# A decoder layer with a top-2 expert FFN: the sorted order is inverted with one-hot products and expert rows are gathered by block, with three shared blocks ahead of the experts and five behind

## The chip, the core and the metric

The kernel runs on one core of a Trainium2 chip, as one launch. The metric is device time in microseconds, from the first to the last instruction and what lies around them; lower is better. PE is TensorE, DVE VectorE, ACT ScalarE, POOL GpSimd, SP SyncE.

## The reference

Two sequences of 1024 tokens (2048 in all, D = 256) go through causal self-attention with 16 heads of 64, cross-attention to 154 context rows, and a mixture-of-experts FFN. The last part, on which the change bears, is this:

```python
h_shared = _gelu(xf @ shared_w1 + shared_b1) @ shared_w2 + shared_b2
routing = softmax(xf @ router_w + router_b)
sel_w, sel_idx = top_k(routing, 2)
sel_w = sel_w / (sum(sel_w) + 1e-09)
for e in range(8):
    y = _gelu(xf @ exp_w1[e] + exp_b1[e]) @ exp_w2[e] + exp_b2[e]
    residual = residual + combine[:, e:e + 1] * y
out = x + h_shared + residual
```

`xf` is the layernormed residual stream, 2048 rows of 256 numbers; the hidden width is 1024. All is float32, and the kernel splits most matmul operands into a high and a low part (`_hi`, `_lo`) to keep that precision.

## The kernel before, in words

**Stages.** Attention runs first, one turn for a pair of heads and a sequence, then a loop over 16 tiles of 128 tokens (`tiles(cycle, ...)`, software-pipelined) with the output product, cross-attention, third layernorm (`xn3`) and the router's logits. POOL stores each `xn3` tile in DRAM (`x3`, L734), and ACT and DVE keep it turned and split in `xT_hi`, `xT_lo`. The FFN follows, in blocks of 256 tokens (`BLK`, two tiles): eight shared blocks, which read `xT`, and `MAX_BLOCKS` = 23 expert blocks, enough for any split of the 4096 (token, choice) pairs into blocks of one expert.

**One block.** PE computes the hidden rows into `sc` (`ffn_in`, L1619, 48 matmuls), ACT applies gelu by quarters (L1366), DVE splits them (`hidden_parts`, L1086 and L1087), and PE multiplies by the second weights into `acc` (`ffn_out`, L1726, 48 matmuls). Weights come by DMA from SP as `w1_raw` and `w2_raw`; ACT makes the high part (L1306, L1358), DVE the low one (`w1_low` L961, `w2_low` L1048). DVE adds the shared result and its bias to `x_sb` (L1109, L1111), or an expert's bias, into `yb` (L1133), which SP stores in DRAM as `y_sorted`.

**Order.** After the last tile DVE picks the two experts of each token (L1034 to L1044), PE counts them with two matmuls (L1711, L1712), and DVE turns the counts into `block_expert`, the expert of each block, and `dest`, the place of each pair in the sorted order (L1053 to L1077). SP loads all of `x3` back into SBUF (L561). POOL then scatters its rows by `dest` into `x_sorted` (L747, 32 indirect DMAs of 128 rows), which SP zeroed at the start of the program (L489, 46 stores of `zero_rows`). Each expert block loads its 256 rows from there (`load_rows`, L571) into `xb`, and PE turns them (`turn_block`, L1734, in the middle of the block before it). For four shared blocks (`FIRST`) PE doesn't need `x_sorted`. PE waits for `dest_ready` ahead of the first `ffn_out`.

**End.** When the last expert result is stored, POOL gathers the two result rows of each token (L754, 32 gathers, a ring of eight tiles), beside the last four shared blocks, and DVE adds them with their weights (`combine`, L1118 and L1120). The last two tiles are combined after the last shared block. SP stores the output tile by tile, as `final_done` rises.

**Start.** POOL prepares constants (L609 to L651) one after another, and only then the low part of the first attention weights (`weights_low`, L656).

## Time and profile before

| what | us |
|---|---|
| median of 3 runs | 1357.69 (1356.84 to 1359.8) |
| profiled execution, its own time | 1361.29 |
| its span, first to last instruction | 1359.6 |
| PE busy | 1269.5 (93%) |
| DVE busy | 1035.6 (76%) |
| ACT busy | 852.3 (63%) |
| POOL busy | 501.3 (37%) |
| chain that ended last | PE 76%, DVE 8%, ACT 7% |

The profile is of one execution, whose own time lies 3.6 us above the median. Busy shares are over the whole span; the 40 slices of the page show PE at nine tenths nearly everywhere but in the first, and in three between 950 and 1055 us. Only the last stage, from 1040 us on, moves over 200 GB/s.

### The profile page before, as it was taken

The page shows a single profiled execution, that of the slowest core. Times are in us where ns is not written, and L with a number is a line of the kernel's source. Part 1 is how long each engine was busy: PE and PEld are TensorE (multiplying, and loading weights), DVE is VectorE, ACT ScalarE, POOL GpSimd, SP SyncE. Part 2 cuts the span into 40 slices and gives each one's busy share as a digit, 9 for nine tenths or more (in the row PEclk, how much of TensorE's full clock was granted, in tenths as well). Part 3 has the DMA queues.
Part 4 walks back from the last instruction along what each step waited for, and adds up shares of the span by engine and source line. Part 5 has one row for each costly group of instructions (what it writes and reads, how often), then busy time and mean ns, then how long its engine had stood idle before and what let it go on. Part 6 is the DMA issues. An engine that isn't in the chain of part 4 may idle for free.

```text
span 1359.6 us, 28612 instructions
## 1 busy us (share of the span) xinstructions
PE 1269.5 (93%) x9118; PEld 1143.2 (84%) x9118; DVE 1035.6 (76%) x2124; ACT 852.3 (63%) x1950; POOL 501.3 (37%) x537
## 2 busy tenths in 40 slices
PE   5899999999999999999889999999698999999997
PEld 3688888888888888888768888888697999999997
DVE  7677787777778777777767777777666888888878
ACT  4577777777777777777744454444334666666651
POOL 4546677656667765665011000001270000000035
PEclk9899999999999999999999999999698999999999
DMA  6301010011101001100431111101426667666745
GB/s 184 112 16 44 17 43 24 23 43 31 43 15 43 27 20 43 32 30 19 129 114 44 44 44 47 44 25 43 143 101 209 223 224 218 213 218 217 229 133 148
DMA packets 120267, 122.99 MB, mean 90 GB/s; under 512 B 20482, under 2 KB 109078, under 8 KB 120086
## 3 DMA queue, kind: packets, MB, share of 16 engines
q1 hardware_dynamic: 116374, 111.81, 26.6%
q0 software_dynamic: 3840, 10.49, 2.4%
q8 instruction: 30, 0.49, 0.2%
q14 instruction: 23, 0.19, 0.0%
HBM read 93.31 MB, written 28.97 MB: 90 GB/s over the span
## 4 chain that ended last, share of the span: by engine, by line
PE 76%; DVE 8%; ACT 7%; issue 3%; POOL 3%; DMA 2%; DVEq 0%; ACTq 0%; SPq 0%; POOLq 0%
PE sc L1619 11%; PE acc L1726 11%; PE acc L1522 11%; PE acc L1450 9%; PE sc L1503 8%; PE tp L1551 8%; PE acc L1575 4%; PE acc L1699 3%; POOL x_sorted L747 2%; PE sc L1604 2%; ACT arena L1221 2%; PE tp L1679 2%; ACT arena_r L1229 2%; DVE arena_r L852 1%; PE sc L1607 1%
## 5 line engine op out<-in xcount | busy, mean ns | idle before, releaser
L843 DVE TENSOR_REDUCE arena<-sc 128x1 f32<-128x128 f32 (+7 forms) x256 | 191.8, 749 | 73.7 <-PE sc L1506 73.6
L852 DVE TENSOR_TENSOR arena_r<-tp,arena_r 128x512 fp32r<-128x512 f32 (+3 forms) x384 | 201.1, 551 | 42.0 <-ACT arena_r L1229 36.6
L1221 ACT ACTIVATE arena<-sc,arena 128x128 f32<-128x128 f32 (+7 forms) x256 | 190.3, 743 | 29.7 <-DVE arena L843 29.7
L1229 ACT ACTIVATE arena_r<-tp 128x512 fp32r<-128x512 f32 (+3 forms) x384 | 176.5, 492 | 38.3 <-PE tp L1551 32.2
L1503 PE MATMUL sc<-arena_r 128*128 128x512 f32 (+3 forms) x768 | 195.3, 363 | 3.7 <-ACT arena L1221 3.7
L1366 ACT ACTIVATE arena<-sc,b1T 128x256 f32<-128x256 f32 x248 | 104.0, 471 | 148.1 <-PE sc L1619 137.7
L1726 PE MATMUL acc<-arena_r 128*128 128x256 f32 x1488 | 188.5, 287 | 8.7 <-DVE arena_r L1048 8.7
L1726 PEld LDWEIGHTS acc<-arena_r 128*128 128x128 f32 x1488 | 183.4, 195 | 8.8 <-issue 8.8
L1522 PE MATMUL acc<-arena_r 128*128 128x256 f32 (+1 forms) x1280 | 177.5, 286 | 14.0 <-DVE arena_r L852 7.9
L1551 PE MATMUL tp<-ident,arena 128*128 128x128 f32 x1152 | 177.7, 280 | 11.4 <-DVE arena_r L852 11.4
L1522 PEld LDWEIGHTS acc<-arena_r 128*128 128x128 f32 x1280 | 162.4, 192 | 18.1 <-DVE arena_r L852 9.2
L687 POOL TENSOR_TENSOR arena_r<-wo_sb,arena_r 64x512 fp32r<-64x512 f32 x120 | 154.1, 1284 | 8.3
L1503 PEld LDWEIGHTS sc<-arena_r 128*128 128x128 f32 x768 | 133.9, 192 | 23.8 <-ACT arena L1221 4.5
L1551 PEld LDWEIGHTS tp<-ident,arena 128*128 128x128 f32 x1152 | 123.8, 142 | 19.0 <-DVE arena_r L852 16.1
L672 POOL CAST arena_r<-wo_sb 64x512 fp32r<-64x512 f32 x120 | 73.0, 608 | 180.3 <-ACT wo_sb L1193 163.6
L1619 PE MATMUL sc<-arena_r 128*128 128x256 f32 x1104 | 136.9, 284 | 0.0
L1619 PEld LDWEIGHTS sc<-arena_r 128*128 128x128 f32 x1104 | 134.8, 193 | 0.0
L754 POOL DMA_INDIRECT context<-y_sorted,dest x16 | 16.2, 1011 | 292.0 <-DMA y_sorted<-arena 287.4
L1450 PE MATMUL acc<-xT_hi,arena_r 128*128 128x512 f32 x384 | 116.6, 426 | 3.1 <-POOL arena_r L656 2.0
L1236 ACT ACTIVATE arena<-acc 64x256 f32<-64x256 f32 x128 | 48.4, 378 | 69.4 <-PE acc L1522 67.0
L1087 DVE TENSOR_TENSOR arena_r<-arena,arena_r 128x512 fp32r<-128x512 f32 x124 | 86.2, 696 | 4.3
L861 DVE TENSOR_TENSOR x_sb<-acc,arena 64x256 f32<-64x256 f32 x128 | 53.8, 421 | 44.3 <-ACT arena L1236 41.2
(200 smaller groups left out, 2334.4 us busy)
## 6 DMA issues: line engine op xcount, KB each, us to landing
arena<-in_L_ffn_exp_w_dram SPq DMA_DIRECT2D x23, 1024.0 KB, 5.6
arena<-in_L_ffn_exp_w_dram SPq DMA_DIRECT2D x46, 512.0 KB, 3.8
x_sb<-row_inverses SPq DMA_DIRECT2D x32, 256.0 KB, 3.8
attention_out<-x_sb SPq DMA_DIRECT2D x16, 512.0 KB, 2.7
arena<-attention_out SPq DMA_DIRECT2D x16, 512.0 KB, 4.0
x_sorted<-zero_rows SPq DMA_DIRECT2D x46, 128.0 KB, 1.9
arena<-x_sorted SPq DMA_DIRECT2D x23, 256.0 KB, 3.6
y_sorted<-arena SPq DMA_DIRECT2D x23, 256.0 KB, 5.5
```

The lines of the kernel that those rows point to most:

```text
L687: i = pool.tensor_tensor(lo[h][other[h], at], new[own[h], :], hi[h][own[h], at].bitcast(F32), ALU.subtract)
L843: v.tensor_reduce(neg_max[:, s % 2:s % 2 + 1], sc[:, (s % 2) * 1024:(s % 2) * 1024 + n], AX.X, ALU.max, negate=True).then_inc(max_done, 1)
L852: v.tensor_tensor(probT_lo[h][:, t0:t0 + m, at], tp[k][:, 0:m * P].rearrange("p (a b) -> p a b", b=P), probT_hi[h][:, t0:t0 + m, at].bitca ...
L1221: act.activation(prob[s % 2][:, 0:n], sc[:, (s % 2) * 1024:(s % 2) * 1024 + n], ACT.Exp, bias=neg_max[:, s % 2:s % 2 + 1], accum_out=row_s ...
L1229: act.activation(probT_hi[h][:, t0:t0 + m, i % 2 * P:(i % 2 + 1) * P], tp[k][:, 0:m * P].rearrange("p (a b) -> p a b", b=P), ACT.Copy).the ...
L1366: y = act.activation(h_raw[k % 2][:, i, :], sc[:, k * 512 + i * BLK:k * 512 + (i + 1) * BLK], ACT.Gelu, bias=b1T[:, ds(first_bias + 2 * k ...
L1450: mm = pe.matmul(bank[:], w[:, kind, c, :], x[:, c, tokens], start=(i == 0), stop=(i == len(terms) - 1))
L1503: pe.matmul(sc[:, at + n0:at + n0 + w], q_parts[b][h][:, i * P:(i + 1) * P], k[b][h][:, n0:n0 + w], start=(r == 0), stop=(r == 1 and not l ...
L1522: mm = pe.matmul(acc[0][:, cols], v_parts[b][:, r, h * P:(h + 1) * P], part[h][:, r, cols], start=(r == 0 and part is probT_hi), stop=(r = ...
L1551: tr = pe.transpose(tp[k][:, r * P:(r + 1) * P], prob[h][:, (t0 + r) * P:(t0 + r + 1) * P], ident[:])
L1619: mm = pe.matmul(sc[:, k * BLK:(k + 1) * BLK], w[:, c, at], x(c), start=(i == 0), stop=(i == len(terms) - 1))
L1726: mm = pe.matmul(acc[tt][:, 0:D], h[:, k, rows], w[:, k, :], start=(k == 0 and i == 0), stop=(k == FJ - 1 and i == 2))
```

## The change

Nothing is scattered. `zero_rows`, `x_sorted`, its 46 zeroing stores, the load of `x3` and the 32 scatters go. Instead `invert_order` (DVE) splits each `dest` into a row (0 to 127) and a tile (0 to 45, as a multiple of 128), compares both with iotas, and so makes bf16 one-hot matrices: `row_hot`, 128 wide for each of 32 (choice, tile) pairs, and `tile_token`, 46 columns that hold the token's tile and 46 that hold its row. `tokens_of_slots` (PE) sums the 32 products, which gives for each of 5888 slots the token that stands there (0 for an empty slot); `take_slots` (DVE) makes indices of them. POOL gathers the rows of each expert block straight from `x3` with two indirect DMAs, as soon as `xb` is free. The raw second weights of the shared FFN are loaded into `wo_sb` (`w2_first`) as soon as the tile loop is done with it, and their split, with half of the first block's gelu, moves into the last cycles of the tile loop. `hidden_part` (DVE), `hidden_quarter` (ACT) and `w2_high` (ACT) are the bodies of the old loops as functions of their own.

`FIRST` is 3. The sb2 bias of the first three blocks and the expert weights are computed behind the experts; the last two tiles are combined ahead of the last block's sum.

```diff
-    FIRST = NSH // 2
+    FIRST = 3
...
-            for n in range(MAX_BLOCKS * TT):
-                sp.dma_start(xs[n * P:(n + 1) * P, :], zero_rows[:]).then_inc(xs_zero, 16)
...
-            sp.wait_ge(logits_taken, NT)
-            for u in range(2):
-                sp.wait_ge(x3_stored[u], 16 * (NT // 2))
...
-            load_w2(sw2.rearrange("(c p) f -> p c f", p=P), 0)
-            for half in range(2):
-                sp.dma_start(x3_rows[half], x3_dram.rearrange("(t p) d -> p t d", p=P)[:, half * RING:(half + 1) * RING, :]
-                             ).then_inc(x3_loaded, 16)
+            load_w2(sw2.rearrange("(c p) f -> p c f", p=P), 0, w2_first)
             sp.wait_ge(experts_ready, 1)
...
                 e = sp.value_load(block_expert[0:1, ds(n, 1)], min_val=0, max_val=NE - 1)
-                if store:
-                    load_rows(n)
                 sp.wait_ge(w1_ready, n * 2 + 2)
                 sp.dma_start(w1_raw, ew1[ds(e, 1)].rearrange("a (c p) f -> p (a c) f", p=P)).then_inc(w1_in, 16)
-                if not store:
-                    sp.wait_ge(scattered, 16 * 2 * NT)
-                    load_rows(n)
                 if store:
                     store_results(n - 2)
+                elif isinstance(n, int) and n == 0:
+                    sp.wait_ge(slots_done, 1)
...
-            pool.memset(zero_rows[:], 0.0).then_inc(consts_ready, 1)
+            for to, width, by in ((of_row, P, 1), (of_tile, SLOT_TILES, P), (of_token, NT, 1)):
+                step(pool.iota(block_words[:, 0:width], [[by, width]], base=0, channel_multiplier=0,
+                               allow_small_or_imprecise_dtypes=True))
+                step(pool.tensor_copy(to[:], block_words[:, 0:width]))
+            pool.iota(row_no[:], [[0, 1]], base=0, channel_multiplier=1,
+                      allow_small_or_imprecise_dtypes=True).then_inc(consts_ready, 1)
...
-            for t in range(NT):
-                for k in range(2):
-                    pool.indirect_dma_start(xs, bass.IndirectOffsetOnAxis(ap=dest[:, k, t:t + 1], axis=0),
-                                            x3_rows[t // RING][:, t % RING, :], None).then_inc(scattered, 16)
+            pool.wait_ge(slots_ready, 1)
+            for n in range(MAX_BLOCKS):
+                pool.wait_ge(xb_turned, n + FREE)
+                for tt in range(TT):
+                    at = n * TT + tt
+                    pool.indirect_dma_start(xb[:, tt, :], None, x3_dram,
+                                            bass.IndirectOffsetOnAxis(ap=slots[:, at:at + 1], axis=0)).then_inc(xb_in, 16)
...
+            def invert_order():
+
+                of_dest = dest[:].rearrange("p k t -> p (k t)")
+                step(v.tensor_scalar(dest_bits[:, 0, :], of_dest, P - 1, None, ALU.bitwise_and))
+                step(v.tensor_scalar(dest_bits[:, 1, :], of_dest, SLOT_MASK, None, ALU.bitwise_and))
+                step(v.tensor_copy(dest_row[:], dest_bits[:, 0, :]))
+                step(v.tensor_copy(dest_tile[:], dest_bits[:, 1, :]))
+                v.wait_ge(x3_free, NT + FREE)
+                step(v.tensor_tensor(tile_hot, dest_tile[:].unsqueeze(2).to_broadcast([P, 2 * NT, SLOT_TILES]),
+                                     of_tile[:].unsqueeze(1).to_broadcast([P, 2 * NT, SLOT_TILES]), ALU.is_equal))
+                for k in range(2):
+                    of_choice = slice(k * NT, (k + 1) * NT)
+                    v.tensor_tensor(tile_token[:, of_choice, 0:SLOT_TILES], tile_hot[:, of_choice, :],
+                                    of_token[:].unsqueeze(2).to_broadcast([P, NT, SLOT_TILES]), ALU.mult)
+                v.tensor_scalar(tile_token[:, :, SLOT_TILES:], tile_hot, row_no[:], None, ALU.mult)
+                for k in range(2):
+                    of_choice = slice(k * NT, (k + 1) * NT)
+                    v.tensor_tensor(row_hot[:, of_choice, :], dest_row[:, of_choice].unsqueeze(2).to_broadcast([P, NT, P]),
+                                    of_row[:].unsqueeze(1).to_broadcast([P, NT, P]), ALU.is_equal).then_inc(hot_ready, 1)
...
+            add_shared(0, 0)
+            hidden_parts(1)
+            invert_order()
+            add_shared(1, 1)
+            hidden_part(2, 0)
+            hidden_part(2, 1)
+            take_slots()
+            hidden_part(2, 2)
+            hidden_part(2, 3)
+            w1_low(1)
+            take_rows(0)
+            add_shared(2, 2)
...
-            shares = [range(0), range(0, 3), range(3, 8), range(8, 14)]
+            shares = [range(0), range(0, 4), range(4, 8), range(8, 12), range(12, NT)]
...
+                add_bias(range(own * TT, (own + 1) * TT))
+                combine(share)
+                add_shared(own, own + MAX_BLOCKS)
...
+            def tokens_of_slots():
+
+                for k in range(2):
+                    pe.wait_ge(hot_ready, k + 1)
+                    for t in range(k * NT, (k + 1) * NT):
+                        mm = pe.matmul(tp[1][:, 0:2 * SLOT_TILES], row_hot[:, t, :], tile_token[:, t, :],
+                                       start=(t == 0), stop=(t == 2 * NT - 1))
+                mm.then_inc(slots_done, 1)
...
-            pe.wait_ge(dest_ready, 2)
-            ffn_out(0, 0)
-            with pe.Fori(0, FIRST - 2) as j:
-                shared_in(j + 1, 0)
-                ffn_out(j + 1, 0)
-            shared_in(FIRST - 1, 0)
-            ffn_out(FIRST - 1, 0, lambda: turn_block(0))
+            pe.wait_ge(logits_taken, NT)
+            pe.wait_ge(o2_ready, NT)
+            ffn_out(0, 0, count_experts, FJ // 2)
+            shared_in(1, 0)
+            ffn_out(1, 0)
+            shared_in(2, 0)
+            tokens_of_slots()
+            ffn_out(2, 0, lambda: turn_block(0))
```

Three places show the new order. The first is PE behind the first shared block's hidden rows. Before, the counts (L1711, L1712) stand ahead of `ffn_out`, which waits for `dest_ready`:

```order
L1711 MATMUL acc<-route,lower 128x128 [waits both_ready]
L1712 MATMUL acc<-route,ones 128x128
L1726 MATMUL acc<-arena_r 128x256 [waits h_ready,w2_ready,ffn_taken,dest_ready]
L1726 MATMUL acc<-arena_r 128x256 x11
L1726 MATMUL acc<-arena_r 128x256 [waits w2_ready,h_ready]
```

Now (L1789 and L1790 are the counts, L1812 is `ffn_out`):

```order
L1812 MATMUL acc<-arena_r 128x256 [waits h_ready,ffn_taken,w2_ready,o2_ready,logits_taken]
L1812 MATMUL acc<-arena_r 128x256 x11
L1812 MATMUL acc<-arena_r 128x256 [waits w2_ready,h_ready]
L1812 MATMUL acc<-arena_r 128x256 x11
L1789 MATMUL tp<-route,lower 128x128 [waits both_ready]
L1790 MATMUL tp<-route,ones 128x128
L1812 MATMUL acc<-arena_r 128x256 [waits w2_ready,h_ready]
```

The counts moved behind half of the block's second product, and the wait for `dest_ready` is gone from PE.

The second is DVE between the second and the third shared block, as it is now; nothing of this stood there before (L975 and L976 are the split of the hidden rows, L1157 the sum with `x_sb`, L1133 to L1135 `take_slots`):

```order
L1118 TENSOR_TENSOR arena<-dest_tile,of_tile 128x1472 [waits x3_free,vector_step]
L1122 TENSOR_TENSOR arena<-arena,of_token 128x16x46 [waits vector_step]
L1122 TENSOR_TENSOR arena<-arena,of_token 128x16x46
L1124 TENSOR_SCALAR arena<-arena,row_no 128x32x46
L1127 TENSOR_TENSOR context<-dest_row,of_row 128x2048 x2
L1157 TENSOR_TENSOR x_sb<-acc,x_sb 128x256 [waits ffn_done]
L1157 TENSOR_TENSOR x_sb<-acc,x_sb 128x256 [waits vector_step]
L975 CAST arena_r<-arena 128x512 [waits vector_step,ffn_done,gelu_done]
L976 TENSOR_TENSOR arena_r<-arena,arena_r 128x512 [waits vector_step]
L975 CAST arena_r<-arena 128x512 [waits gelu_done]
L976 TENSOR_TENSOR arena_r<-arena,arena_r 128x512 [waits vector_step]
L1133 TENSOR_SCALAR block_ge<-tp 128x46 [waits slots_done]
```

The third is POOL at the start of the program. Before:

```order
L649 IOTA block_no 128x184 [waits pool_step]
L651 MEMSET zero_rows 128x256 [waits pool_step]
L656 TENSOR_TENSOR arena_r<-wo_sb,arena_r 128x768 [waits w_hi_ready,consts_ready]
```

Now:

```order
L648 IOTA block_no 128x184 [waits pool_step]
L651 IOTA block_ge 128x128 [waits pool_step]
L653 CAST of_row<-block_ge 128x128 [waits pool_step]
L651 IOTA block_ge 128x46 [waits pool_step]
L653 CAST of_tile<-block_ge 128x46 [waits pool_step]
L651 IOTA block_ge 128x16 [waits pool_step]
L653 CAST of_token<-block_ge 128x16 [waits pool_step]
L654 IOTA row_no 128x1 [waits pool_step]
L660 TENSOR_TENSOR arena_r<-wo_sb,arena_r 128x768 [waits w_hi_ready,consts_ready]
```

Seven small instructions took the place of one memset, ahead of `weights_low`.

## Rows read from the trace of the kernel before

**Rows 1.** Busy time by stretches: stretch, length, PE, PEld, DVE, ACT, POOL, PE clock, DMA share, GB/s.

```profile
940.00:980.00 40.00, 26.35 (x160) 24.12 (x160) 24.95 (x80) 15.49 (x35) 3.50 (x5) 0.75 0.34 111
...
1020.00:1040.00 20.00, 13.22 (x91) 12.81 (x91) 9.77 (x25) 7.27 (x15) 2.04 (x2) 0.83 0.57 205
...
1100.00:1200.00 100.00, 100.00 (x839) 100.00 (x838) 86.07 (x142) 63.73 (x121) 0.00 (x0) 1.00 0.69 217
```

**Rows 2.** Instructions in order of time, PE, 965 to 1040 us: start, duration, idle before and releaser.

```profile
965.39 0.61 PE L1646 MATMUL acc<-rw_sb,arena 128*128 128x8 f32 x4 [0.75 <-ACT xT_hi L1340]
...
970.15 0.49 PE L1711 MATMUL acc<-route,lower 128*128 128x128 f32 x2 [1.21 <-DVE route L1042]
...
979.53 7.77 PE L1726 MATMUL acc<-arena_r 128*128 128x256 f32 x48 [8.67 <-DVE arena_r L1048]
...
1026.51 1.12 PE L1734 MATMUL tp<-ident,arena 128*128 128x128 f32 x4 [6.29 <-DMA arena<-x_sorted]
1027.28 2.91 PE L1726 MATMUL acc<-arena_r 128*128 128x256 f32 x12
1029.98 6.53 PE L1619 MATMUL sc<-arena_r 128*128 128x256 f32 x48
1037.02 0.66 PE L1734 MATMUL tp<-ident,arena 128*128 128x128 f32 x4 [0.50 <-DMA arena<-x_sorted]
```

**Rows 3.** The same view, POOL: the first and the last but one of 32 scatters.

```profile
978.50 1.22 POOL L747 DMA_INDIRECT x_sorted<-context,dest  x1 [14.18 <-DMA wo_sb<-x]
...
1019.11 1.97 POOL L747 DMA_INDIRECT x_sorted<-wo_sb,dest  x1 [0.30 <-issue]
```

**Rows 4.** The same view, DVE: the last piece of the routing, a split of hidden rows.

```profile
977.25 0.17 DVE L1077 CAST dest<-small 128x16 uint32<-128x16 f32 x1
...
1017.28 0.69 DVE L1087 TENSOR_TENSOR arena_r<-arena,arena_r 128x512 fp32r<-128x512 f32 x1
```

**Rows 5.** Groups by line, DVE, 1044 to 1295 us: count, busy us and mean ns, idle before.

```profile
L961 DVE TENSOR_TENSOR arena_r<-arena,arena_r 128x1024 fp32r<-128x1024 f32 x43 | 50.6, 1215 | 0.0
L1086 DVE CAST arena_r<-arena 128x512 fp32r<-128x512 f32 x84 | 35.4, 422 | 32.0 <-ACT arena L1366 32.0
```

**Rows 6.** The chain of waits that ended last, around the first expert blocks: start, duration.

```profile
1028.06 8.91 DMA arena<-x_sorted
...
1049.63 5.76 PE acc L1726 x48
...
1061.15 0.44 PE tp L1734 x4
```

**Rows 7.** DMA issues: count, size, median us from issue to landing.

```profile
y_sorted<-arena SPq DMA_DIRECT2D x23, 256.0 KB, 5.5
...
context<-y_sorted,dest POOLq DMA_INDIRECT x16, 3.0
```

**Rows 8.** The chain of waits again, earlier: PE, 17-column matmuls of the tile loop.

```profile
919.67 0.85 PE acc L1699 x8
```

**Rows 9.** Instructions in order of time, the start: POOL and PE.

```profile
11.39 0.35 POOL L645 IOTA route<- 128x128 f32 x1
11.81 0.24 POOL L647 IOTA block_starts<- 128x64 f32 x1
...
12.63 0.34 POOL L651 MEMSET zero_rows<- 128x256 f32 x1
13.05 1.80 POOL L656 TENSOR_TENSOR arena_r<-wo_sb,arena_r 128x768 fp32r<-128x768 f32 x1
...
14.99 2.04 PE L1450 MATMUL acc<-xT_hi,arena_r 128*128 128x512 f32 x4 [1.96 <-POOL arena_r L656]
```

**Rows 10.** Instructions in order of time, the end: PE, DVE.

```profile
1345.81 5.91 PE L1726 MATMUL acc<-arena_r 128*128 128x256 f32 x48
...
1353.49 0.88 DVE L1109 TENSOR_TENSOR x_sb<-acc,x_sb 128x256 f32<-128x256 f32 x2
...
1356.86 0.48 DVE L1120 SCALAR_TENSOR_TENSOR x_sb<-wo_sb,weight,x_sb 128x256 f32<-128x256 f32 x1
```

More of the change, by code:

```diff
@@ L253, in decoder_layer @@
         block_sums = [sb(f"block_sums{i}", [P, NE // 2 + NE]) for i in range(2)]
-        small = sb("small", [P, 11, NT])
-        first_max, first_at, second_max, second_at, gap, gap_exp, total, inv_total, w_sum, w_inv, destf = [
-            small[:, i, :] for i in range(11)]
+        small = sb("small", [P, 12, NT])
+        first_max, first_at, second_max, second_at, gap, gap_exp, total, inv_total, w_sum, w_inv = [
+            small[:, i, :] for i in range(10)]
+        destf = small[:, 10:12, :]
         ne_small = sb("ne_small", [P, 2, NE])
@@ L984, in cycle @@
                                             acc[1][:, 0:NE], rb_b[:], ALU.add).then_inc(logits_taken, 1)
+                        if tile.j is None and tile.n == NT:
+                            for k in range(3):
+                                w2_low(0, k)
                     if q == 1 and near.real:
@@ L1000, in cycle @@
                             v.tensor_scalar(xn3[last.odd], xn3[last.odd], ln3_r, None, ALU.mult).then_inc(xn3_ready, 1)
+                        if tile.j is None and tile.n == NT:
+                            hidden_part(0, 0)
+                            hidden_part(0, 1)
                     elif q == 3:
@@ L1092, in take_rows, with take_slots @@
+            def take_slots():
+                v.wait_ge(slots_done, 1)
+                step(v.tensor_scalar(slots_f, tp[1][:, 0:SLOT_TILES], float(P), None, ALU.mult))
+                step(v.tensor_tensor(slots_f, tp[1][:, SLOT_TILES:2 * SLOT_TILES], slots_f, ALU.add))
+                v.tensor_copy(slots[:], slots_f).then_inc(slots_ready, 1)
             def take_rows(n):
@@ L1388, in expert_block @@
                     next_block(n + 1)
-            for q in range(4):
-                w2_high(0, q)
-            with act.Fori(0, FIRST - 1) as m:
-                hidden(m, NE * FJ, None)
-            hidden(FIRST - 1, NE * FJ, None)
+            hidden(0, NE * FJ, None, range(2, FJ // 2))
+            hidden(1, NE * FJ, None)
+            act.wait_ge(gap_ready, 1)
+            act.activation(gap_exp, gap, ACT.Exp)
+            act.activation(expd, shifted, ACT.Exp).then_inc(route_exp_done, 1)
+            hidden(2, NE * FJ, None)
             w1_high(1)
```

216 lines of the change are left out of this document (121 added, 95 removed).

## The prediction

> **What bounds the kernel now.** I read the busy shares first (PE 93%, so only what PE waits for is worth anything), then the 40 slices (PE dips at 950 to 985 and 1020 to 1055 us), the busy time by stretches, and PE's instructions in order of time there. In 940 to 980 us PE is busy for 26.35 of 40 us at a granted clock of 0.75, in 1020 to 1040 for 13.22 of 20 at 0.83; from 1100 on it is busy all the time at 1.00 [rows 1]. So the matmul stream itself is the bound, and the loss sits in the passage from the tile loop to the experts and at the two ends of the program.
>
> PE's losses in the passage [rows 2]: 1.2 us ahead of the counts; 8.67 until the first hidden rows are split, because DVE does the whole routing first; that product then takes 7.77 us, where 48 such matmuls take 5.91 [rows 10], so 1.85 more (behind an idle stretch, with a granted clock that mixes 1.2 and 2.4 GHz [rows 1]); 6.29 until the first sorted rows arrive; 12 matmuls in 2.7 instead of 1.45, +1.3; the next 48 in 6.53, +0.6; 0.50 for the second block's rows. Together 20.4 us. The 6.29 are POOL's: it waits 14.18 us for x3 to come back, and 32 scatters at 1.3 us last from 978.5 to 1022.3 [rows 3]. Four shared blocks cover only a part of that.
>
> In the expert loop a block takes 11.96 us, from the first product at 1049.63 to the end of the next turn of rows at 1061.59, or 5.76 + 5.76 + 0.44 [rows 6], all of it PE. DVE has 32.0 us idle there in 21 blocks, 1.5 us a block [rows 5].
>
> At the end PE is done at 1351.7, and DVE still combines until 1357.3; the first sum of the last block begins 1.77 us late [rows 10]. With the last store the span ends at 1359.6: a tail of 7.9 us.
>
> **The change, part by part** (times on the clock of the old trace).
>
> 1. *Early split and gelu.* The weights come under the tile loop, where DMA is nearly idle. ACT's new work goes into gaps, except that two gelu quarters (0.84 each, with a table load of 1.28) now stand ahead of the last turned copy: the gelu of the second quarter ends about 0.6 us after the copy began, so the last logits' product moves from 965.4 [rows 2] to 966.2, with DVE's low part 0.8 later. PE then does the second half of the hidden rows (24 of 48 matmuls, 2.9 us) until 969.3, the first half of `ffn_out`, whose parts are ready, until 972.2, the counts (0.8; their input is ready 4.8 us behind the logits, at 971.0) and the second half until 975.9. DVE ends the choice of experts at 971.3, and two splits of 1.15 (0.42 + 0.69 [rows 4, 5]) with a low part of 0.6 between them end at 974.2, in time. 1.2 + 8.67 + 1.85 of loss become 0.8.
>
> 2. *Second shared block.* From 974.2 DVE does the counting (6.0 us; it ended at 977.4 before [rows 4], 6.5 us after the counts began to arrive, and two groups of three operations are now one), the sum of block 0 (0.9) and the first split: 982.3. PE has the hidden rows at 981.7, so it idles 0.65, then needs 5.8 for the product and 5.8 for block 2's hidden rows: 993.9. DVE's other three splits end at 985.8.
>
> 3. *invert_order.* A float32 operation of two tensors on DVE took 0.69 us for 512 elements and 1.215 for 1024 [rows 4, 5]: 1.03 ns an element and 0.16 fixed. At that rate the new ones are 1.69 (1472 elements), 2 x 0.92 (736) and 2 x 2.28 (2048), 8.1 in all; the one with a scalar goes like a cast, 512 in 0.422 [rows 5], so 0.9; four of 32 elements at 0.2 [rows 4]. Sum 9.9 us. The trace has no bf16 operation with a repeated operand. From below, all of it at twice the rate (the cast's), it is 5.7. I take 9.9, since rows of the same kind of operation give it. The Trainium skill (VectorE: DVE Perf Modes, What auto-detection actually checks) says that an operation of two tensors takes two elements a cycle only when each is 16-bit with step one; a repeated operand has step zero, so by it 9.9 stands; at full double rate the sum below would be 3 us better.
> So DVE is done at 995.7, when PE has had block 2's hidden rows for 1.8 us.
>
> 4. *32 one-hot products.* New PE work. Eight matmuls of 17 columns take 0.85 us [rows 8], 0.106 each; these have 92 columns in bf16. From below 0.08 each, from above twice the row. I take 0.1: 3.2 us, half of it while DVE makes the second half. Then DVE must add block 1 (0.9) and split a part (1.15): `ffn_out` of block 2 starts at 997.9. That is 4.0 behind 993.9: 3.2 of work and 0.8 idle.
>
> 5. *Slots to first rows.* DVE splits one more part (999.0) and makes the slots in three small operations: 999.7. POOL issues two gathers, 0.96 + 0.3 apart, the second at 1001.2. A gather lands 3.0 us after its issue [rows 7], but here 2 MB of weights and biases of the first expert go out together: the old row load took 8.91 us behind such weights on one queue [rows 6]. The gathers have a queue of their own; I take 4.5, bounds 3.0 and 8.9: rows at 1005.7. PE has done six of the eight parts of its product by 1002.3, and the turn of rows stands there. Idle 3.4, where 6.29 was.
>
> 6. *Clock.* Rests of slow matmuls behind these shorter gaps: 0 to 3.7 (1.85 + 1.3 + 0.6 before); I take 1.5.
>
> The passage: 20.4 lost before, 0.8 + 0.65 + 4.0 + 3.4 + 1.5 = 10.4 now, **-10.0 us**. Moving a shared block behind the experts costs PE nothing: it is 48 + 48 matmuls either way.
>
> 7. *Expert loop.* 22 times, two gathers start at the turn of the block before. Issues end after 2.5 us, landing by 2.5 + 5.5 at the most (a store under this load takes 5.5 [rows 7]), 8.0 of 11.5 us. DMA volume is unchanged. **0.**
>
> 8. *End.* The last 32 gathers take 42 us, and five blocks give 57. In the last product DVE ends its splits 2.2 us after PE began, then has two biases (0.9) and four tiles (eight operations of 0.48 with 0.46 to the next, 3.7), so the sum is 0.9 late, 0.9 for the sums and 2.3 for the store: 4.1 instead of 7.9, **-3.8**.
>
> 9. *Start.* PE's first projection waited 1.96 us for POOL's L656, which was held by the constants [rows 9]. Seven instructions at the pitch of their neighbours (iota of 128 columns 0.42 to the next start, of 64 0.31, casts 0.25 to 0.35) are 2.0 us, the memset was 0.42: **+1.6**, on the path. The 46 zeroing stores lay on SP with nobody waiting behind them: 0.
>
> Sum -10.0 - 3.8 + 1.6 = -12.2. Against the profiled execution's own 1361.3 that is 1349.1; against the median, 3.6 lower, 1345.5. What counts as no change is within 0.2%, 2.7 us.
>
> **Rivals.**
> *Better by a term or two* (DVE at the double rate, -3; clock -1.5; start only 1.0): 1339 to 1341. For it: the new operands are 16-bit. Against: their repeats. Chance 0.17.
> *The gap stays*: DVE is the only engine between shared block 1 and the slots, and anything that it does longer, or a landing of 8.9, goes straight to PE: +4.4, and doubled matmuls +3. 1350 to 1352. For it: the 8.91 of rows 6. Chance 0.17.
> *Rows late in every block* (the slower side): `xb` is single, so each block's rows are asked for only at the turn before, and from POOL, while DVE runs without a break. If the longest issue, 1.97 [rows 3], comes twice and the landing takes 8.9, rows come after 0.2 + 1.97 + 0.3 + 1.97 + 8.9 = 13.3 us: 1.8 a block, 40 us in all, 1385. It decides above a landing of 8 to 9 us in every block; the kernel is slower than before from 0.55 us a block on (12.2 / 22). Against it: a median of 3.0. The Trainium skill (SBUF — State Buffer, SBUF: two separate sides) warns of this: POOL can't write the descriptors of its DMAs while DVE holds their shared port in a two-port mode. Here the scatters ran beside busy DVE at 0.96 to 1.97 us, so the trace agrees in kind, with a hold of at most 1 us. Chance 0.06.
> *DVE held by the gathers*: if each stands still for a whole issue, 1.9 us a block against 1.5 idle, +0.4 x 22 = 9: 1354. Against: beside the scatters its split took 0.69 as ever [rows 4]. Chance 0.05.
> The change can't fail to do what it says, as the scatter is gone from the program.
>
> **How the numbers follow.** The forecast has 0.55, with 1341 to 1350 of its own. The range 1338.5 to 1352 takes in the first two rivals. Slower by over 0.2% is only the late rows (0.06); within 0.2% is the worst of the DVE hold or of the standing gap (0.03); faster is the rest, 0.91.
>
> **What would show it.** Right: PE without a gap over 1 us from the tile loop to the products of the slots; those products 2.5 to 4 us; one wait for rows of 2 to 5 us ahead of the first turn; expert blocks still 11.96; first projection at 16.6 instead of 15.0; a tail near 4.1 us. Wrong: row_hot's comparisons at 1.2 us instead of 2.3; PE waiting for `xb` in the loop; blocks of over 12.1 us.

## The result, and the profile after

| kernel | time, us (median, range, runs) | ratio to the kernel before, 95% interval |
|---|---|---|
| before | 1358.74 (1356.84 to 1361.15, 4) | 1 |
| changed | 1345.78 (1344.37 to 1348.84, 4) | 0.9907 [0.9881, 0.9933] |
| changed, once more on another occasion (`changed_again`) | 1346.00 (1344.79 to 1348.52, 4), before 1360.28 | 0.9898 [0.9881, 0.9915] |

The change saves 13.0 us by the medians, just under one per cent, where 12.2 were forecast; both intervals lie clear of 1. The predicted 1345.5 is 0.3 us off, and part of that closeness is luck: the median of the kernel before came out 1.05 us above the 1357.69 from which I forecast, and the saving 0.8 above the forecast one. The profiled execution of the changed kernel took 1344.54 us with a span of 1342.9. The two profiled executions are 16.8 us apart, but that of before was 2.6 us slower than its median and that of after 1.2 faster, so 3.8 us of it are no part of the change.

Busy time by stretches of the changed kernel (columns as in [rows 1]):

```profile
940.00:980.00 40.00, 35.41 (x254) 33.58 (x253) 29.45 (x86) 17.58 (x39) 2.29 (x4) 0.87 0.02 8
960.00:1020.00 60.00, 53.14 (x441) 52.23 (x441) 49.25 (x106) 23.93 (x48) 8.26 (x8) 0.95 0.31 104
...
1100.00:1200.00 100.00, 100.00 (x839) 100.00 (x838) 86.23 (x142) 63.28 (x122) 18.59 (x16) 1.00 0.73 218
```

Where PE was busy for 26.35 of 40 us [rows 1] it now is for 35.41. The expert loop is as full as before, with POOL's gathers beside it (18.59 us).

Instructions in order of time, PE, the passage from the tile loop to the experts, to be read against [rows 2]:

```profile
956.78 2.04 PE L1736 MATMUL acc<-w_outT,arena 128*128 128x256 f32 x4 [0.35 <-DVE logits L1011]
...
964.72 0.61 PE L1722 MATMUL acc<-rw_sb,arena 128*128 128x8 f32 x4 [1.26 <-ACT xT_hi L1421]
...
968.10 3.04 PE L1812 MATMUL acc<-arena_r 128*128 128x256 f32 x24
970.97 0.38 PE L1789 MATMUL tp<-route,lower 128*128 128x128 f32 x2
...
981.35 5.99 PE L1812 MATMUL acc<-arena_r 128*128 128x256 f32 x48 [1.27 <-issue]
...
992.81 1.71 PE L1797 MATMUL tp<-arena,context 128*128 128x92 bf16 x32
995.89 4.54 PE L1812 MATMUL acc<-arena_r 128*128 128x256 f32 x36 [1.38 <-issue]
1003.36 1.12 PE L1820 MATMUL tp<-ident,arena 128*128 128x128 f32 x4 [2.93 <-DMA arena<-x,slots]
1004.13 2.77 PE L1812 MATMUL acc<-arena_r 128*128 128x256 f32 x12
1006.74 5.92 PE L1695 MATMUL sc<-arena_r 128*128 128x256 f32 x48
1012.49 0.60 PE L1820 MATMUL tp<-ident,arena 128*128 128x128 f32 x4
1012.84 5.99 PE L1812 MATMUL acc<-arena_r 128*128 128x256 f32 x48
...
1024.43 0.60 PE L1820 MATMUL tp<-ident,arena 128*128 128x128 f32 x4
```

The 8.67 us ahead of block 0's product and the 1.21 ahead of the counts are gone; the product runs in two halves of 3.1 us around the counts. Three waits are left behind the last logits, 1.27, 1.38 and 2.93 us, and behind the last one 12 matmuls take 2.77 us at a lower clock (granted 0.50 from 1004 to 1006 us, 1.2 GHz). The wait ahead of the last logits grew from 0.75 to 1.26. From one **turn** (PE turns a block's rows, L1820) to the next a block takes 11.94 us.

The first row is a good **mark**: it is the output product of the last tile, ahead of everything that the change alters but the start. From it to the first expert block's product (1012.84) are 56.06 us. In the kernel before these two stood at

```profile
958.20 2.05 PE L1660 MATMUL acc<-w_outT,arena 128*128 128x256 f32 x4 [0.35 <-DVE logits L983]
...
1037.43 6.00 PE L1726 MATMUL acc<-arena_r 128*128 128x256 f32 x48
```

79.23 us apart, with one shared block of 11.46 more ahead. So the passage is 11.7 us shorter.

DVE in the same view, `invert_order` and what follows; these operations had no row before:

```profile
985.22 1.69 DVE L1118 TENSOR_TENSOR arena<-dest_tile,of_tile 128x1472 bf16<-128x1472 bf16 x1
986.94 1.76 DVE L1122 TENSOR_TENSOR arena<-arena,of_token 128x736 bf16<-128x736 bf16 x2
988.62 0.60 DVE L1124 TENSOR_SCALAR arena<-arena,row_no 128x1472 bf16<-128x1472 bf16 x1
989.13 4.49 DVE L1127 TENSOR_TENSOR context<-dest_row,of_row 128x2048 bf16<-128x2048 bf16 x2
993.54 0.88 DVE L1157 TENSOR_TENSOR x_sb<-acc,x_sb 128x256 f32<-128x256 f32 x2
```

POOL in the same view, against [rows 3]: the gathers that took the scatters' place, for the first block and for the third.

```profile
998.33 1.09 POOL L752 DMA_INDIRECT arena<-x,slots  x1 [35.42 <-DVE slots L1135]
999.73 1.81 POOL L752 DMA_INDIRECT arena<-x,slots  x1 [0.31 <-issue]
...
1013.36 1.37 POOL L752 DMA_INDIRECT arena<-x,slots  x1 [6.41 <-PE tp L1820]
1015.04 0.95 POOL L752 DMA_INDIRECT arena<-x,slots  x1 [0.30 <-issue]
```

The start (against [rows 9]) and the end (against [rows 10]): PE's first projection, its last product, and DVE's last sum, which now is DVE's last operation.

```profile
16.59 2.05 PE L1526 MATMUL acc<-xT_hi,arena_r 128*128 128x512 f32 x4 [3.53 <-POOL arena_r L660]
...
1332.32 5.91 PE L1812 MATMUL acc<-arena_r 128*128 128x256 f32 x48
...
1339.29 0.76 DVE L1157 TENSOR_TENSOR x_sb<-acc,x_sb 128x256 f32<-128x256 f32 x2
```

PE ends at 1338.23, the span at 1342.9: a tail of 4.7 us instead of 7.9.

### The profile page after: what moved, and what is told of

It is laid out like the page before. It is cut to its first block and busy times, and to the rows that moved or that the text cites. A ratio compares the mean times of both kernels' runs of the same rounds, so it can differ in the third digit from the quotient of the medians.

```text
span 1342.9 us, 28475 instructions
## 1 busy us (share of the span) xinstructions
PE 1261.5 (94%) x9150; PEld 1135.3 (85%) x9150; DVE 1043.8 (78%) x2134; ACT 852.7 (64%) x1950; POOL 521.7 (39%) x557
## 5 line engine op out<-in xcount | busy, mean ns | idle before, releaser
L1812 PE MATMUL acc<-arena_r 128*128 128x256 f32 x1488 | 186.9, 286 | 2.6 <-issue 2.6
L1627 PE MATMUL tp<-ident,arena 128*128 128x128 f32 x1152 | 176.6, 279 | 11.4 <-DVE arena_r L857 11.4
L1812 PEld LDWEIGHTS acc<-arena_r 128*128 128x128 f32 x1488 | 181.5, 193 | 2.9 <-issue 2.9
L752 POOL DMA_INDIRECT arena<-x,slots x46 | 53.6, 1165 | 238.5 <-PE tp L1820 196.0
L976 DVE TENSOR_TENSOR arena_r<-arena,arena_r 128x512 fp32r<-128x512 f32 x124 | 87.1, 702 | 4.3
```

The costliest lines, as they stand in the source:

```text
L1627: tr = pe.transpose(tp[k][:, r * P:(r + 1) * P], prob[h][:, (t0 + r) * P:(t0 + r + 1) * P], ident[:])
L1812: mm = pe.matmul(acc[tt][:, 0:D], h[:, k, rows], w[:, k, :], start=(k == 0 and i == 0), stop=(k == FJ - 1 and i == 2))
```

## The experiments

All are edits of the changed kernel. Because the mark itself moves from profile to profile (below), a variant is read by its distances from the mark to the first turn of rows and to the first expert block's product. Ratios are to the kernel before on the same occasion, whose median was 1358.7 (1358.2 for e5 to e8, 1360.3 for e9 to e12 and changed_again):

| kernel | time, us | ratio, interval | mark | first turn | first product |
|---|---|---|---|---|---|
| changed | 1345.78 | 0.9907 | 956.78 | 46.58 | 56.06 |
| changed_again | 1346.00 | 0.9898 [0.9881, 0.9915] | 958.16 | 46.74 | 56.32 |
| e1_consts_late | 1343.14 | 0.9890 [0.9873, 0.9906] | 955.25 | 46.56 | 56.15 |
| e2_slots_sooner | 1344.09 | 0.9894 [0.9877, 0.9910] | 957.66 | 46.68 | 55.05 |
| e3_four_ahead | 1346.26 | 0.9914 [0.9897, 0.9930] | 957.21 | 54.80 | 63.10 |
| e4_split_late | 1354.53 | 0.9970 [0.9961, 0.9980] | 957.59 | 56.20 | 65.73 |
| e5_dense_pass | 1347.16 (one run) | | 957.69 | 49.40 | 57.76 |
| e6_row_hot_scalar | 1347.52 | 0.9913 [0.9897, 0.9930] | 959.42 | 47.44 | 55.80 |
| e7_gathers_twice | 1361.01 | 1.0020 [1.0009, 1.0031] | 959.06 | 50.92 | 61.49 |
| e8_gathers_thrice | 1408.75 | 1.0372 [1.0354, 1.0389] | 959.22 | 51.91 | 62.77 |
| e9_tail_back | 1348.76 (one run) | | 958.91 | 46.85 | 56.43 |
| e10_b2_late | 1346.56 (one run) | | 958.40 | 46.77 | 56.30 |
| e12_best | 1345.09 | 0.9889 [0.9873, 0.9906] | 956.72 | 47.51 | 57.08 |

**The start.** The seven instructions for the constants go from ahead of `weights_low(0)` to behind `v_main`:

```
-            for to, width, by in (...):  iota, cast      # ahead of consts_ready
-            pool.iota(row_no[:], ...)
+            (the same instructions behind pool.wait_ge(v_main_ready, 1))
```

> Theory (my step 9 mis-sized): the seven constants hold the first projection back by 1.6 us, but PE makes that up within 60 us, because it then runs its matmuls at the full clock sooner; in the changed kernel's trace it stands at 57 us only 0.25 us behind the kernel before. Then the first projection begins at 14.9 to 15.0 us instead of 16.6, and the time moves by 0 to -0.3 us. Rival (step 9 as predicted): the 1.6 us lie on the path, and the kernel ends 1.6 us sooner, 1344.2 where the changed kernel has 1345.8; the tile loop's first instructions then start 1.6 us earlier as well.

The first projection began at 14.55, 2.0 us sooner (1.6, and the 0.42 of the memset that before had there). Late in the attention one and the same operation, the 360th of this line, started at 639.68 in the changed kernel and 1.43 us sooner here:

```profile
639.68 0.27 DVE L857 TENSOR_TENSOR arena_r<-tp,arena_r 128x128 fp32r<-128x128 f32 x1
```

```profile
638.25 0.27 DVE L857 TENSOR_TENSOR arena_r<-tp,arena_r 128x128 fp32r<-128x128 f32 x1
```

In the eleven profiles with the constants at the start it stands at 639.5 to 641.2, in e12, the other one without, at 637.58: no overlap. So PE does not make the 2 us up by then, and my theory, taken from one profile of after, fell. From there to the mark the profiles spread more. The mark lay at 956.8 to 959.4 in the eleven, mean 958.2, and at 955.25 and 956.72 in the two; among those with the same granted clock of 0.97 from 640 to 700 us (after, e2, e3, e4: mean 957.3) the lead is 1.3 us. Step 9's mechanism stands; how much of its 1.6 us reaches the end is known to about one us only, and the intervals of e1 and the changed kernel overlap.

**The early split.**

```
-                            hidden_part(0, 0); hidden_part(0, 1)          # DVE, in the tile loop
-            hidden_part(0, 2) ... hidden_part(0, 3)                       # DVE, ahead of the counting
+            hidden_parts(0)                                               # behind it
-            ffn_out(0, 0, count_experts, FJ // 2)                         # PE
+            count_experts(); ffn_out(0, 0)
```

> The splits of the first hidden rows go back behind the counting, and the counts ahead of block 0's product, as in the kernel before; the weights and the two first gelu quarters stay early. Theory (the losses add, as my step 1 had it): PE idles from about 968 to 977 again, and the time grows by 8 to 10 us. Rival (DVE's chain to the slots is the path, and PE's lateness is partly made up there): DVE's own work up to the slots is the same, PE comes 8 us late to the slots' products, where DVE has been ready; the waits of 1.27, 1.38 and part of the 2.93 us vanish, the first turn moves from 1003.4 to about 1008.5, and the time grows by 5 to 6 us.

The first product came 9.7 us later and the time grew by 8.75 us; the idle stretch is back:

```profile
978.51 8.26 PE L1808 MATMUL acc<-arena_r 128*128 128x256 f32 x48 [7.38 <-issue]
...
1013.79 0.66 PE L1816 MATMUL tp<-ident,arena 128*128 128x128 f32 x4 [3.31 <-DMA arena<-x,slots]
```

Block 1's hidden rows began 11.5 us later than in the changed kernel, and 1.9 of that are made up by the first product: the wait of 1.27 vanishes and the one of 1.38 falls to 0.78. The wait for rows stays (3.31), since the slots' products, and so the gathers, stand behind PE's own late work. Taking this order back costs two thirds of the whole saving. That does not make the order worth as much by itself: in the kernel before the first turn lay 68.3 us behind the mark, when the scatters were done, and not when PE was. An early split with the scatters kept was not run; by rows 2 and 3 PE would only have waited longer for the first rows. The 48 matmuls behind the idle stretch took 8.26 us, 2.3 more than elsewhere.

**Three or four shared blocks ahead.** `FIRST = 4`, block 3 inserted ahead of the first turn, shares of 0, 6, 6 and 4 tiles at the end.

> Four shared blocks ahead and four behind, all else as in the changed kernel. Theory: the wait of 2.93 us for the first rows goes, as block 3's 11.5 us cover it, and PE ends 2.9 us sooner; but the 32 gathers of the results need 42 us and now get four blocks of 11.5 us, so they last until about 1340, and the combine behind them ends the kernel 1 to 2 us later than now: +1 to +2 us. Rival (the gathers at the end aren't what ends it): the 2.9 us come through, 1343. Second rival (moving the block was where the change's gain came from): back towards 1353 to 1358.

PE had no wait at the first turn, and the first product came at 63.10 us; with the block's 11.46 that is 4.4 us sooner than in the changed kernel (2.93 of the wait, the rest slow matmuls behind it). The time did not fall (+0.5). At the other end the gathers' issues last until 1336.6, DVE waits for one of them and is late with splits, and PE with its last two products, by 1.30 and 1.33 us; the tail is 5.9 us for 4.7:

```profile
1328.16 0.48 DVE L1168 SCALAR_TENSOR_TENSOR x_sb<-context,weight,x_sb 128x256 f32<-128x256 f32 x1 [1.03 <-DMA wo_sb<-y_sorted,dest]
```

```profile
1331.43 5.99 PE L1815 MATMUL acc<-arena_r 128*128 128x256 f32 x48 [1.33 <-issue]
```

So the move of a block from ahead to behind is paid with 4.4 us at the first turn and earns about as much at the end: near zero in sum, in itself. (The shares of the combine had to change with it, 0, 6, 6 and 4 tiles; the two were not separated.)

**When do the first rows come?**

```
             add_shared(1, 1)
+            take_slots()
             hidden_part(2, 0)
             hidden_part(2, 1)
-            take_slots()
```

> DVE turns the slots into row numbers straight after the sum of block 1, before the first two splits of block 2. Theory (the wait of 2.93 us for the first rows hangs on the moment at which the slots are known): slots at 995.1 instead of 997.4 on the changed kernel's clock, gathers issued 2.3 us sooner, first rows 2 us sooner; the product of block 2 starts 0.5 us later (its first split waits for the three small operations). The wait at the first turn falls from 2.93 to 0.3 to 0.8, the wait ahead of the product grows from 1.38 to 1.9; sum -1.5 to -2 us. Rival (the landing, not the issue, sets it: the first weights and biases fill the DMA engines until about 1003): the rows come at 1003 whatever the issue, the wait at the turn stays at 2.4 to 2.9, and the time changes by less than 0.5 us.

The chain of waits in the changed kernel and in this one, from the second issue on:

```profile
999.73 3.59 DMA arena<-x,slots
```

```profile
998.49 5.81 DMA arena<-x,slots
```

The gathers went out 2.1 us sooner, counted from the mark, and the rows came at the same distance, 46.68 instead of 46.58. The rival holds: sooner issues land no sooner. They meet the 2 MB of weights and biases (in this run the DMA engines are busy without a break from 998 to 1002 us, at up to 421 GB/s), and the rows land at 1004.30, 0.2 us behind the last of the biases. What was gained, 1.0 us, is clock: PE rests 0.94 instead of 2.93 us at the turn, and the 12 matmuls behind it take 1.68 instead of 2.77, though the 36 ahead, behind a rest of 1.88, take 6.05 instead of 4.54. Then the other half of that pair:

```
-            sp.dma_start(b2_all[:], ...)           # ahead of load_block(1)
+            in load_block(1), behind its first weights; DVE waits for it in the block
```

> The 1 MB of expert biases is asked for behind the second block's first weights, 6.5 us later, so that only 1 MB of weights shares the DMA engines with the first two gathers instead of 2 MB. Theory (my step 5: the landing is slowed by what goes out beside it): the first rows land 0.5 to 1.5 us sooner, and the wait at the first turn falls from 2.93 to 1.4 to 2.4 us. Rival (the gathers' own queue and POOL's issue set it): 2.7 to 3.1 us as now. The biases may land too late for the first results; then DVE waits there, ahead of block 0's results, by up to 1 us, without PE.

The wait stayed at 2.98, the second gather's landing at 3.64. Yet the DMA engines were nearly idle meanwhile, and POOL was still issuing (the last three figures of the first line are PE's clock, the DMA share and GB/s):

```profile
1002.00:1004.00 2.00, 0.19 (x2) 0.00 (x0) 1.59 (x2) 0.00 (x0) 1.30 (x1) 1.00 0.13 47
```

```profile
1001.48 1.81 POOL L753 DMA_INDIRECT arena<-x,slots  x1 [0.30 <-issue]
```

This issue took 1.81 us, as in the changed kernel, against 1.01 in e2, and the rows landed 1.8 us behind its end in both. So with the late issue POOL's issue sets the landing and not the load; with the sooner issue the load does. What makes this one issue 0.8 us longer was not tested. Both edits together were not run either.

**DVE's rate.** One more product of each half of `row_hot` by itself, in place:

> Each half of the one-hot rows is multiplied by itself once more (ones and zeros stay), a 16-bit operation of two tensors with no repeated operand, of the same 2048 elements for which the comparison with repeated operands took 2.24 us. Theory (the repeat holds the comparison at the single rate, as in step 3): the dense product takes about half, 1.1 to 1.3 us, both together 2.4 us, and since DVE's chain is the path there the first turn comes 2.4 us later. Rival (16-bit operations of two tensors run at the single rate anyway): 2.2 us each, and the first turn 4.5 us later. Second rival (DVE has slack here, PE is the path): the product of block 2 starts less than 1 us later.

```profile
990.26 2.28 DVE L1127 TENSOR_TENSOR context<-dest_row,of_row 128x2048 bf16<-128x2048 bf16 x1
992.58 1.22 DVE L1129 TENSOR_TENSOR context<-context 128x2048 bf16<-128x2048 bf16 x1
```

2.28 us with repeated operands, 1.22 without, for the same elements: the repeat is what holds `invert_order` at the single rate. That one is a comparison and the other a multiplication does not explain it: L1122 is a multiplication with one repeated operand, and its 736 elements take 0.92 us. By the Trainium skill (VectorE: DVE Perf Modes, What auto-detection actually checks) an operation of two tensors gets two elements a cycle only where each of them is 16-bit with step one; the trace agrees. The first turn came 2.8 us later for 2.4 us more on DVE, so DVE's chain is the path there.

```
-                    v.tensor_tensor(row_hot[:, of_choice, :], <dest_row repeated>, <of_row repeated>, ALU.is_equal)
+                    for t in range(k * NT, (k + 1) * NT):
+                        i = v.tensor_scalar(row_hot[:, t, :], of_row[:], dest_row[:, t:t + 1], None, ALU.is_equal)
```

> The two comparisons of 2048 elements become 32 comparisons of 128 elements with one number per partition, the form in which 1472 elements took 0.60 us. Theory (that form runs at 0.35 ns an element and starts cost about 0.05 us): 0.1 us each, 3.2 us in all instead of 4.49, and the first turn comes 1.3 us sooner. Rival (the fixed part decides, as small operations here start 0.2 us apart): 6.4 us, and 1.9 us later.

```profile
991.86 5.29 DVE L1127 TENSOR_SCALAR context<-of_row,dest_row 128x128 bf16<-128x128 bf16 x32
```

0.165 us apart, between the two guesses, and slower than the pair of 2.28: the first turn came 0.9 us later.

**The margin in the expert loop.** Extra gathers into an unused place ahead of the real ones:

```
+                for extra in range(2):             # or 4
+                    pool.indirect_dma_start(y_got[0][:, extra, :], None, x3_dram, <slots of tile n * TT + extra % TT>)
```

> Each expert block first gathers its two tiles of rows into an unused place, then into its own: four indirect DMAs a block. Theory (step 7: the rows have 11.5 us and need about 7.5): rows come 2.5 us later, 10 us behind the turn, still in time; only the first wait grows by 2.5 us: +2 to +3 us in all, blocks stay at 11.95. Rival (rows are late as soon as the landing grows, or DVE is held by POOL's DMAs): blocks of 12.2 us and more, +5 to +15 us.

> The same with four extra gathers a block, six in all. Theory (the slack in the loop is 3 to 4 us, and beyond it each us is lost in each block): rows come 5 us later, 12.4 us behind the turn, so each of 21 blocks grows by 0.5 to 1.2 us: +10 to +25 us, and 5 us at the first wait. Rival (the landing shrinks when issues spread, or the slack is larger): blocks stay under 12.1 us, +5 us in all.

With two extra, six of the blocks' turns waited, for example

```profile
1130.25 0.66 PE L1824 MATMUL tp<-ident,arena 128*128 128x128 f32 x4 [1.58 <-DMA arena<-x,slots]
...
1155.13 0.66 PE L1824 MATMUL tp<-ident,arena 128*128 128x128 f32 x4 [0.78 <-DMA arena<-x,slots]
```

by 5.2 us in all, and the first turn by 7.28 instead of 2.93. The kernel is 15 us slower by the medians, all of the change's saving. In the profiles, 14.6 us apart, the first product comes 5.4 us later, the loop takes 6.9 more (the waits, and slow matmuls behind them), and the mark, which the edit does not touch, lies 2.3 later. My theory (+2 to +3) was wrong; the landings grew as well, to 8.4 us at the most where the changed kernel has 6.5. With four extra 20 turns of the loop waited, 48.9 us with the first one, and the kernel is 63 us slower than the changed one. In two places there POOL stood still between two issues:

```profile
1120.39 1.02 POOL L752 DMA_INDIRECT context<-x,slots  x1 [0.31 <-issue]
1126.17 0.94 POOL L752 DMA_INDIRECT context<-x,slots  x1 [4.76 <-issue]
```

and PE waited 4.74 us. Why POOL stood is not settled. The rival "rows late in every block" is a true mechanism: two more gathers a block, with 2.5 us of issues and longer landings, are enough to begin it.

**The end.** Biases and rows of the last two tiles behind the last sum:

```
-                combine(share); add_shared(own, own + MAX_BLOCKS)       # biases and range(12, NT) ahead of the sum
+            add_bias(range(NT - TT, NT)); combine(range(NT - TT, NT))   # behind the loop of shares
```

> In the last shared block the biases and the gathered rows of the last two tiles go back behind the last sum, as in the kernel before. Theory (step 8: what stands behind the last sum is on the path): DVE is free 4.6 us earlier, so the sum begins about 0.3 us behind PE's end instead of 1.06, but 0.9 + 1.85 us stand behind it; the tail (PE's last matmul to the end of the span) grows from 4.7 to 6.5 to 7 us. Rival (the last gathers set the end, in whatever order DVE takes them): the tail stays within 0.5 us of 4.7.

```profile
1340.78 0.88 DVE L1157 TENSOR_TENSOR x_sb<-acc,x_sb 128x256 f32<-128x256 f32 x2 [1.89 <-PE acc L1809]
...
1344.16 0.48 DVE L1167 SCALAR_TENSOR_TENSOR x_sb<-wo_sb,weight,x_sb 128x256 f32<-128x256 f32 x1
```

PE ended at 1340.74, the span at 1346.9: 6.2 us instead of 4.7. The sum began at once, and what stands behind it cost 1.5 us net, a little under the 1.8 to 2.3 expected. The order at the end is about half of the tail's gain; the other half I ascribe to the five blocks, not four, that lie over the gathers; e3's tail of 5.9 us speaks for it, but it was not run alone, and e9 is one run.

**A candidate.** Late constants, the two products with token numbers on POOL, the one with a scalar behind the comparisons, the slots after the first split. PE's 32 products then wait for all of it:

```
-                    v.tensor_tensor(tile_token[:, of_choice, 0:SLOT_TILES], tile_hot[...], <of_token repeated>, ALU.mult)
+            pool.wait_ge(tiles_ready, 1); pool.tensor_tensor(<the same>)
             hidden_part(2, 0)
+            take_slots()
             hidden_part(2, 1)
-            take_slots()
```

> A candidate for a better kernel than both: the seven constants stand behind POOL's start, as before; the two products of the one-hot tiles with the token numbers (0.88 us each on DVE) go to POOL, which is idle there, and the one with a scalar behind the comparisons; the slots are made after the first split of block 2. Theory (DVE's chain from the counts to the slots is the path, and the start is too): the wait of 1.38 us ahead of block 2's product goes, slots 2 us sooner, rows 2.3 us sooner, and 1.6 to 2.0 us at the start: 4 us less than the changed kernel, 1341 to 1342. Rival (POOL's products take longer than the 6 us that DVE needs for the comparisons, or POOL and DVE slow each other): slots later than now, and only the start's 2 us, or less, remain.

> The changed kernel itself once more, beside the candidate, on the same chip: a ratio of 0.991 to the kernel before, within 0.001, and the first turn 46.6 us after the last tile's output product. The trace tells how much two profiles of the same kernel differ by their clock alone.

```profile
986.02 3.50 POOL L751 TENSOR_TENSOR arena<-arena,of_token 128x736 bf16<-128x736 bf16 x1 [23.17 <-DVEq L1127]
989.49 3.45 POOL L751 TENSOR_TENSOR arena<-arena,of_token 128x736 bf16<-128x736 bf16 x1
```

```profile
988.17 3.50 DVE L1130 TENSOR_TENSOR context<-dest_row,of_row 128x2048 bf16<-128x2048 bf16 x1
991.59 1.75 DVE L1132 TENSOR_SCALAR arena<-arena,row_no 128x1472 bf16<-128x1472 bf16 x1
```

The rival's number came, but only half of its reason. POOL and DVE did slow each other. The first comparison began at 985.96, just ahead of POOL, and took its 2.29 us; the second took 3.50, and the operation with a scalar 1.75 instead of 0.60, until POOL was done. The Trainium skill (SBUF — State Buffer, SBUF: two separate sides) has DVE and POOL share one pair of ports as an exclusive lock, held for a whole instruction, where DVE's operation has two inputs in SBUF or runs in a two-port mode and POOL's reads SBUF. The trace agrees: the rows fit an alternation in which each instruction of POOL waits for one of DVE and then holds the next one up by 3.50 - 2.29 = 1.2 us. So most of POOL's 3.5 us is waiting; by this estimate its own work is about 1.2 us a product, where DVE takes 0.92. POOL alone was not run.

The slots, however, were not later than in the changed kernel: counted from the mark they were ready 1.3 us sooner, and the second gather went out 1.9 us sooner. Its landing took 6.42 us instead of 3.59, 0.2 us behind the last of the biases, as in e2. The first turn came 0.8 us later than in changed_again, and only the start's gain is left: 1345.09 to 1346.00 us, not resolved by the intervals. No version was found that is clearly faster than the changed kernel; e1 has the best median, and e12 the same ratio to within 0.0001.

## Why the prediction came out, step by step

1. *Early split*: 1.2 + 8.67 + 1.85 became 0.75, forecast 0.8. (The last logits came 7.94 us behind the mark, 7.19 before.) Right, and e4, with the old order, brings the idle stretch back.
2. *Second shared block*: wait of 1.27, forecast 0.65. The size was off: DVE rests 0.59 us between the sum of block 0 and its first split, which I left out. The profile names the sum's signal; behind block 1's sum the same wait takes 0.23, so the rest of it stays open.
3. *`invert_order`*: from 984.36 to 993.5, 9.2 us for 9.9. The two-tensor forms came out as worked out (1.69; 0.92; 2.28); the one with a scalar took 0.60 instead of 0.9. The single rate is shown by e5.
4. *One-hot products*: 1.71 us instead of 3.2, the term that was off most. I took a price near that of the 17-column products (0.106 each [rows 8]) where these took 0.053, under my lower bound of 0.08. The step that failed is this price: the row that I took it from has f32 weights. Loading 128x128 of them took 0.191 us each, loading bf16 here 0.097, and in both cases the products come at a little over half of that; that the load sets the price is a reading of these two cases, not tested. The wait behind them was 1.38 for 0.8; 3.1 for 4.0 in all.
5. *First rows*: 2.93 for 3.4. The landing from the second issue was 3.59, forecast 4.5, while POOL's first issue began 0.9 us behind the slots, where I had 0.2, and its second took 1.81: two misses of opposite sign. That the landing is slowed by the weights beside it holds only for a sooner issue (e2, e12: 5.8 and 6.4).
6. *Clock*: slow matmuls behind the last wait (12 in 2.61 us from start to start instead of 1.44; the turn 0.77 instead of 0.36): 1.6 for 1.5.
   The terms make 0.75 + 1.27 + 3.1 + 2.93 + 1.6 = 9.65 lost where 20.4 were, -10.75; from mark to product it is -11.7 (-11.4 in changed_again), forecast -10.0. Most of what is in no term lies in the kernel before: the slow turn of rows cost 0.4 us there too (0.77 instead of 0.36 [rows 2]), which my 20.4 left out and the 1.6 here takes in, and the counts took 0.71 us there (970.15 to 970.86) and take 0.36 here.
7. *Expert loop*: 0, as forecast. Its reason, "8.0 of 11.5 us", claimed a margin of at least 3.5 us. In the changed kernel's trace the rows of a block land 2.9 to 6.7 us ahead of their turn; the least is at the last block, whose second gather landed 6.5 us behind its issue, at 1260.57, with the turn at 1263.43:

```profile
1254.03 0.94 POOL L752 DMA_INDIRECT arena<-x,slots  x1 [0.30 <-issue]
```

   So the margin was sized nearly right. What I left out is that the landing itself grows with more gathers (up to 8.4 in e7), so that 2.5 us more of issues use up more than 2.5 us of margin.
8. *End*: -3.2 for -3.8. The four tiles' operations took 3.9 us for 3.7, so the sum began 1.06 behind PE's end for 0.9, took 0.76 for 0.9, and from its end to the last store's were 2.85, not 2.3. The store is the term that was mis-sized.
9. *Start*: +1.6 at the first projection, as forecast (14.99 to 16.59); e1 shows that its cause is the constants.

Sum: -11.7 - 3.2 + 1.6 = -13.3, the medians -13.0, the forecast -12.2. (In this pair of profiles the mark moved by -1.4 and not +1.6, as the kernel before was profiled 2.6 us above its median.) The forecast was 0.8 us short: steps 3 to 5 came out 1.4 us better than forecast and steps 2 and 8 1.2 us worse, which is luck, and the 0.9 us in no term makes up the rest. Of the signs that I named ahead, two did not come: PE had a gap of over 1 us between the tile loop and the slots' products (1.27), and these products took 1.71 us and not 2.5 to 4. The tail was 4.7 and not 4.1. Of the rivals, "better by a term or two" named the wrong term (DVE's rate); "the gap stays" was bounded by a landing of 8.9 that did not come; "DVE held by the gathers" is refuted in the loop as a cost, where its splits took 0.70 and its casts 0.45 us on average (0.42 before [rows 5]) and blocks kept their length, but DVE is held by POOL's arithmetic (e12).

## What to carry to other kernels

Ask what the next wait hangs on before moving work. Here two parts need each other: the exchange of 32 scatters for gathers by block brought the first rows from 68.3 to 46.6 us behind the mark, and the order on DVE (split first, count later) brought PE there in time; without the order two thirds of the saving go (e4), and without the exchange PE would still have waited for the scatters (not run). After it three short chains (DVE to the slots, POOL's issue, the load beside the gathers) end within 2 us of each other, so that no single edit of the passage gained more than 1. A transfer that is hidden should be reported with its margin: the trace gives the distance from landing to use, and adding to the transfer shows whether it also slows itself down. Read variants by distances between marks in the trace and not by absolute times, as the upstream part of the same program moved by 2.6 us.

## What the runs showed of the hardware

- The same instructions up to the mark started it between 956.8 and 959.4 us in eleven profiles. The granted clock of single stretches differs: in 640 to 700 us 0.97 in the profile of after and 0.91 in changed_again, e6 and e9, whose marks lie 1.4 to 2.6 us later. It is not all of it: e7 and e8 have 0.94 there, and marks 2.3 and 2.4 us later.
- What a rest costs PE afterwards is not in proportion to it: behind 1.38 us of rest 36 matmuls ran in 4.54 us, behind 1.88 us (e2) in 6.05, at a granted clock of 0.50 (1.2 GHz) from 998 to 1000 us; behind 0.94 us 12 matmuls ran in 1.68, behind 2.93 in 2.77.
- 32 products of 92 bf16 columns took 1.71 us, 0.053 each, half of what 17 f32 columns took.
- Beside DVE's operations of two tensors an instruction of POOL on 736 bf16 elements lasted 3.5 us, most of it waiting for DVE, and held DVE up by 1.2 us in turn (e12).
- The issue of a gather of 128 rows took POOL 0.94 to 1.81 us in the changed kernel. The landing, counted from the start of the issue, was 2.7 us at the least, 4.0 in the median and 6.5 at the most; with two more gathers a block 8.4 at the most (e7).
